# Attention: ScalarE empties the turned rotated q and k and scales the normalised rows; gathering with a place per tile

**Trace summary.** The page is one execution under the profiler, slowest core; times in us unless marked ns, Lnnn a source line. Parts: engine busy times, 40 slices in busy tenths (PEclk is TensorE's granted clock), DMA queues, the critical chain, the costliest instruction groups (busy, mean ns, idle before and its releaser), DMA issues. The chain is left out here.

```text
span 2561.0 us, 45928 instructions
## 1 busy us (share of the span) xinstructions
PE 2042.7 (80%) x14866; PEld 1655.1 (65%) x14867; DVE 1669.2 (65%) x3460; ACT 767.1 (30%) x2343; POOL 1212.9 (47%) x1596
## 2 busy tenths in 40 slices
PE   6999967776899999699988037878759999857776
PEld 5777746766789998688888025656448777533332
DVE  4666648995877767444343557777546676548897
ACT  3444422210411111122111014444335455423332
POOL 2444437985555555444340636555424554403333
PEclk9999969995999999899999568889779999889998
DMA  4222336552543333443332640110040111040111
GB/s 148 75 97 100 116 106 146 131 105 106 184 136 102 102 104 122 134 139 117 125 102 74 203 144 17 42 33 33 34 140 26 58 41 42 34 132 34 49 49 41
DMA packets 117087, 238.38 MB, mean 93 GB/s; under 512 B 12704, under 2 KB 33824, under 8 KB 114944
## 3 DMA queue, kind: packets, MB, share of 16 engines
q1 hardware_dynamic: 97920, 180.56, 21.0%
q0 software_dynamic: 9856, 39.85, 5.0%
q10 hardware_dynamic: 9216, 16.78, 3.2%
HBM read 160.97 MB, written 76.19 MB: 93 GB/s over the span
## 5 line engine op out<-in xcount | busy, mean ns | idle before, releaser
L92 PE MATMUL moes_gu_ps<-moes_xT_hi,moes_wu_hi 128*128 128x256 f32 x704 | 202.6, 288 | 8.4 <-DVE moes_wd_lo L1720 8.4
L93 PE MATMUL moes_gu_ps<-moes_xT_lo,moes_wu_hi 128*128 128x256 f32 x704 | 202.3, 287 | 0.0
L94 PE MATMUL moes_gu_ps<-moes_xT_hi,moes_wu_lo 128*128 128x256 f32 x704 | 202.0, 287 | 0.0
L418 POOL TENSOR_SCALAR cross_p_sb<-cross_p_sb,cross_rsum 128x256 f32<-128x256 f32 x256 | 120.0, 488 | 107.9 <-DVE cross_rsum L808 107.9
L92 PE MATMUL moee_gu_ps<-moee_xT_hi,moee_w_hi 128*128 128x256 f32 x504 | 146.7, 291 | 26.7 <-issue 26.7
L686 ACT ACTIVATE cross_p_sb<-cross_s_ps,cross_nmax 128x256 f32<-128x256 f32 x256 | 118.4, 488 | 155.5 <-DVE cross_nmax L802 155.5
L418 POOL TENSOR_SCALAR mha_p_sb<-mha_p_sb,mha_rsum 128x128 f32<-128x128 f32 (+1 forms) x256 | 104.6, 428 | 125.5 <-DVE mha_rsum L808 125.5
L418 POOL TENSOR_SCALAR gqa_p_sb<-gqa_p_sb,gqa_rsum 128x128 f32<-128x128 f32 (+1 forms) x256 | 118.9, 464 | 74.9 <-DVE gqa_rsum L808 56.4
L686 ACT ACTIVATE mha_p_sb<-mha_s_ps,mha_nmax 128x128 f32<-128x128 f32 (+1 forms) x256 | 104.7, 435 | 155.9 <-DVE mha_nmax L799 155.9
L2227 POOL TENSOR_TENSOR mxf_fine<-mxf_inner,mxf_inverse 128x512 f32<-128x512 f32 x64 | 67.0, 1047 | 174.4 <-DVE mxf_inverse L2388 174.4
L686 ACT ACTIVATE gqa_p_sb<-gqa_s_ps,gqa_nmax 128x128 f32<-128x128 f32 (+1 forms) x256 | 104.7, 435 | 143.6 <-DVE gqa_nmax L799 143.6
(11 more groups left out here) (474 smaller groups left out, 6960.5 us busy)
## 6 DMA issues: line engine op xcount, KB each, us to landing
moee_wraw<-in_moe_experts POOLq DMA_DIRECT2D x24, 768.0 KB, 4.9
sorted_x<-mha_zeros SPq DMA_DIRECT2D x16, 1024.0 KB, 7.7
moes_mx_w<-in_mx_weights SPq DMA_DIRECT2D x48, 256.0 KB, 2.8
moee_x_sb<-sorted_x SPq DMA_DIRECT2D x22, 512.0 KB, 3.9
sorted_y<-moee_o_sb SPq DMA_DIRECT2D x21, 512.0 KB, 3.0
moes_stage<-in_moe_shared SPq DMA_DIRECT2D x11, 768.0 KB, 4.4
convb_strip_hi<-strips ACTq DMA_DIRECT2D x32, 256.0 KB, 3.6
convb_strip_lo<-strips ACTq DMA_DIRECT2D x32, 256.0 KB, 4.1
```

Of the source, the lines that this page charges most:

```text
L92: nc.tensor.matmul(out, lhs[0], rhs[0], start=first, stop=False)
L93: nc.tensor.matmul(out, lhs[0], rhs[1], start=False, stop=False)
L94: return nc.tensor.matmul(out, lhs[1], rhs[0], start=False, stop=last)
L418: last = nc.gpsimd.tensor_scalar(x, x, rsum[:, g % 2, h, tt:tt + 1], out_scale, ALU.mult, ALU.mult)
```

**Starting point.**

| what | before |
|---|---|
| time, median of 3 runs | 2569.11 us (2563.74 to 2571.26) |
| profiled execution's own time | 2562.77 us |
| span of its profile | 2561.0 us |
| TensorE busy | 2042.7 us (80%) |
| VectorE busy | 1669.2 us (65%) |
| ScalarE busy | 767.1 us (30%) |
| GpSimd busy | 1212.9 us (47%) |
| mean granted TensorE clock | 0.905 of full speed |

**Task.**

```python
x = ln(x + mha(x))               # 16 heads of 32, causal
x = ln(x + long_convolution(ctx, ctx, x))
x = ln(x + moe(x))               # 8 experts, top 2, and a gated shared expert
x = ln(x + gqa(x))               # 16 query heads, 4 key heads, rotary, q and k rounded to bf16
x = ln(x + cross_attention(x, ctx))
x = ln(x + mx_ffn(x))            # block-quantised

def ln(x): return (x - mean(x)) / sqrt(var(x) + 1e-5)

# moe: for each token the two chosen experts' rows, weighted, are added to the shared part
out = sum_e cur_e * combine[:, e:e+1] + sigmoid(x @ wg.T) * shared

# gqa rotation, before the scores
or_ = xr * cos - xi * sin;  oi_ = xr * sin + xi * cos
```

**Patch.** In the grouped-query attention ScalarE, and no longer VectorE, copies the turned q (`TQ`) and k (`TK`) from PSUM, under a semaphore of their own; `TQ` moves to the first slot of step 3. The rotation of the first key tile moves from step 3 to the end of step 2. In all three attentions VectorE computes only `shift = -mean * rstd` and ScalarE writes `rstd * r + shift`. The gathering stage is unrolled with a place in SBUF for each of its 16 tiles: no load or gather waits for a buffer, the index copies are gone, shared rows come two tiles to a load, roots are taken for two tiles at a time, and ScalarE writes the normalised rows.

```diff
-                    ([], [("TQ", 0), ("TK", 0), ("N", 1)])]
+                    ([("TQ", 0)], [("TK", 0), ("N", 1)])]
...
                 def scores(g):
...
                     if gqa and g == 0:
-                        pe.wait_ge(job_done, r.count_before(("TK", 0)))
+                        pe.wait_ge(job_copied, r.copied)
...
         @block.scalar
+                def copy_rotated(job):
+                    ps, _ = r.bank(job)
+                    act.wait_ge(job_full, r.count(job))
+                    nc.scalar.activation((qT if job[0] == "TQ" else kT)[:, :, :], ps.bitcast(BF16).rearrange("p (k t) -> p k t", t=T),
+                                         ACT.Copy).then_inc(job_copied, 1)
+
+                def scale_rows():
+                    act.wait_ge(shift_ready, b)
+                    wait(act, y_stored, 16 * b - 16)
+                    for t in range(NT):
+                        last = nc.scalar.activation(y_sb[:, t, :], r_sb[:, t, :], ACT.Identity, bias=shift[:, t:t + 1],
+                                                    scale=rstd[:, t:t + 1])
+                    last.then_inc(y_ready, 1)
...
+                        for job in JOBS[g][p]:
+                            if job[0] == "N" and r.has_x:
+                                split_x(job)
+                            if job[0] in ("TQ", "TK") and r.has_next:
+                                copy_rotated(job)
+                if r.has_prev:
+                    scale_rows()
...
         @block.vector
-                    elif what == "TQ":
-                        last = nc.vector.tensor_copy(qT[:, :, :], ps.bitcast(BF16).rearrange("p (k t) -> p k t", t=T))
-                    elif what == "TK":
-                        last = nc.vector.tensor_copy(kT[:, :, :], ps.bitcast(BF16).rearrange("p (g t) -> p g t", t=T))
                     elif what == "Y":
                         if i == 0:
                             dve.wait_ge(xr_ready, b * NT)
+                            wait(dve, y_ready, b - 1)
...
                     elif stage_of == 3:
                         dve.wait_ge(rstd_ready, b)
-                        wait(dve, y_stored, 16 * b - 16)
-                        for t in range(NT):
-                            last = nc.vector.tensor_scalar(y_sb[:, t, :], r_sb[:, t, :], mv[:, t, 0:1], rstd[:, t:t + 1],
-                                                           ALU.subtract, ALU.mult)
-                        last.then_inc(y_ready, 1)
+                        nc.vector.scalar_tensor_tensor(shift[:, :], mv[:, :, 0], -1.0, rstd[:, :], ALU.mult,
+                                                       ALU.mult).then_inc(shift_ready, 1)
...
                         if rope and (g, n) == (3, 0):
-                            rotate(2)
                             rotate(3)
...
                     if g == 2:
                         layernorm(0)
                         layernorm(1)
+                        if rope:
+                            rotate(2)
```

The gathering stage after the change (its old form is in the kernel above; `mean`, `variance` and `shifts` hold the small operations that their names say):

```diff
+        x_sb = sb("x_sb", [P, N, D], F32)
+        e_sb = [sb(f"e{a}_sb", [P, N, D], F32) for a in range(2)]
...
         @block.sync
+            for m in range(N // 2):
+                sp.dma_start(x_sb[:, 2 * m:2 * m + 2, :], s_rows[m]).then_inc(x_loaded[m], 16)
+            for n in range(N):
                 sp.wait_ge(y_ready, n + 1)
+                sp.dma_start(y_rows[n], e_sb[0][:, n, :]).then_inc(y_stored, 16)
...
         @block.gpsimd
+            def gather(n):
                 for a in range(2):
                     nc.gpsimd.indirect_dma_start(
+                        out=e_sb[a][:, n, :], out_offset=None, in_=sorted_y[0:UNITS * ROWS, :],
+                        in_offset=bass.IndirectOffsetOnAxis(ap=place[a][:, n:n + 1], axis=0)).then_inc(gathered[n], 16)
...
+            LAG = 3
+            for m in range(N // 2 + LAG):
+                if m < N // 2:
+                    gather(2 * m)
+                    gather(2 * m + 1)
+                if m >= LAG:
+                    root(m - LAG)
+
+        @block.scalar
+            for n in range(N):
+                act.wait_ge(shift_ready, n // 2 + 1)
+                nc.scalar.activation(e_sb[0][:, n, :], x_sb[:, n, :], ACT.Identity, bias=shift[:, n:n + 1],
+                                     scale=rstd[:, n:n + 1]).then_inc(y_ready, 1)
...
         @block.vector
+            for n in range(N + 8):
+                if n < N:
+                    dve.wait_ge(x_loaded[n // 2], 16)
+                    dve.wait_ge(gathered[n], 32)
+                    add(0, n, x_sb[:, n, :], first)
+                if 1 <= n <= N:
+                    mean(n - 1)
+                if n < N:
+                    dve.wait_ge(first, n + 1)
+                    add(1, n, x_sb[:, n, :], second)
+                if 2 <= n <= N and n % 2 == 0:
+                    variance(n // 2 - 1)
+                if n >= 9 and n % 2:
+                    shifts((n - 9) // 2)
+                if n < N:
+                    dve.wait_ge(second, n + 1)
+                    nc.vector.bn_stats(stats[:, n, :], x_sb[:, n, :]).then_inc(stat, 1)
```

More of the change, by code:

```diff
@@ L193, in attention @@
         rstd = sb("rstd", [P, NT], F32)
+        shift = sb("shift", [P, NT], F32)
         y_sb = sb("y_sb", [P, NT, D], F32)
@@ L206, in attention @@
         job_hi = sem("job_hi")
-        job_done = sem("job_done")
+        job_done, job_copied = sem("job_done"), sem("job_copied")
         scaled, crossed, rotated = [[sem(f"{n}_{part}") for part in ("q0", "q1", "k0", "k1")] for n in ("scaled", "crossed", "rotated")]
@@ L215, in attention @@
         y_ready, y_stored = sem("y_ready"), sem("y_stored")
-        inverted, mean_ready = sem("inverted"), sem("mean_ready")
+        inverted, mean_ready, shift_ready = sem("inverted"), sem("mean_ready"), sem("shift_ready")
         spare = sem("spare")
@@ L250, in attention, with copied_of @@
         LAST_V = ("KV", 1) if gqa else ("V", 1)
+        def copied_of(jobs):
+            return sum(what in ("TQ", "TK") for what, i in jobs)
         class Round:
@@ L267, in __init__, with wait_done, done, done_before @@
                     self.base = early + (B - 2) * len(STEADY) - 2 + (0 if units else 2)
+                c = copied_of(FIRST)
+                self.copied = ((b + 1) * c if units or has_next else B * c) if c else 0
+                if not units and has_next:
+                    self.done_base = 0
+                elif not has_prev:
+                    self.done_base = len(FIRST) - c
+                elif has_next:
+                    self.done_base = early - 2 * c + (b - 1) * (len(STEADY) - c)
+                else:
+                    self.done_base = early - 2 * c + (B - 2) * (len(STEADY) - c) - 2 + (0 if units else 2)
             def count(self, job):
                 return self.base + self.jobs.index(job) + 1
-            def count_before(self, job):
+            def wait_done(self, eng, n):
+                n = max(n, 0)
+                by_act = copied_of(self.jobs[:n])
+                wait(eng, job_done, self.done_base + n - by_act)
+                if gqa:
+                    wait(eng, job_copied, self.copied + by_act)
+            def done(self, job):
+                n = self.jobs.index(job) + 1
+                return self.done_base + n - copied_of(self.jobs[:n])
+            def done_before(self, job):
                 if isinstance(self.b, int) and self.b <= 1:
@@ L279, in count_before @@
                     before = STEADY
-                return self.base - len(before) + before.index(job) + 1
+                n = before.index(job) + 1
+                return self.done_base + (n - copied_of(before[:n]) - (len(before) - copied_of(before)))
             def count_x(self, job):
@@ L428, in times_sin @@
                     src, dst, heads = (q_sb, qs_sb, H) if part < NT else (k_sb, ks_sb, NG)
-                    pool.wait_ge(job_done, r.count(("Q" if part < NT else "KV", t)))
+                    pool.wait_ge(job_done, r.done(("Q" if part < NT else "KV", t)))
                     x = src[:, t, :].rearrange("p (h r j) -> p h r j", r=2, j=J)
@@ L436, in take_values @@
                 def take_values():
-                    pool.wait_ge(job_done, r.count_before(LAST_V))
+                    pool.wait_ge(job_done, r.done_before(LAST_V))
                     if r.has_prev:
@@ L541, in do @@
                     out, held = r.bank(job)
-                    wait(pe, job_done, r.count(job) - 1 - held)
+                    r.wait_done(pe, r.jobs.index(job) - held)
                     if what in ("V", "QK", "Q", "KV"):
                         if r.units:
-                            pe.wait_ge(job_done, r.base)
+                            r.wait_done(pe, 0)
                         else:
-                            pe.wait_ge(job_done, r.count(("X", i if what == "V" else 1)))
+                            pe.wait_ge(job_done, r.done(("X", i if what == "V" else 1)))
                     if what in ("X", "N"):
@@ L586, in scores @@
```

(85 more changed lines are left out.)

**Estimate beforehand.** Transfers were to bound the gathering stage; in grouped-query attention no engine is full, but VectorE holds up TensorE. Gains of 22, 13 and 6 us sum to 41, shaded to 39: 2530 us, range 2510 to 2552.

**After the run.** Run time went down by 1.3%.

The changed kernel took 2535.72 us (median of 4, 2530.32 to 2540.09) against 2566.43 us before (median of 4): a ratio of 0.9873 with a 95% interval of 0.9852 to 0.9894, so 30.7 us less, faster and clear of noise. The forecast was 2530 us.

The account below looks back on a forecast made before the run.

Parts of the forecast that it names:

- the other two: First and cross attention: only the normalising leaves VectorE, an estimated 0.4 us in each of 14 rounds, 6 us.
- shaded by 2: Whole kernel: the forecast gains sum to 41 us and were lowered to 39 us, giving 2530 us.
- its largest term: Gathering stage: falls from 88 us to 66 us with a place per tile, 22 us less.
- the term of the grouped-query attention: Grouped-query attention: 1.8 us saved in each of seven rounds, 13 us.
- the ring: Gathering stage: VectorE and GpSimd wait for each other, 23.6 us for roots and 9.9 us for a free place.
- the floor: Gathering stage: once the waits go, the transfers stay, 55 us of work for the DMA engines.
- 55 and 8 us: Gathering stage: 55 us of DMA work plus some 8 us for the last tiles and queues not full.
- this step: Last step of a grouped-query round: VectorE holds up TensorE and loses work there; 1.8 us a round, 13 us.
- The other side: Slower kernel, 2589 us: late turned keys and crowded gathers, 35 us lost against 15 won; slower by over 0.3%: 0.04.

**Why the prediction was right in sum, and wrong about the grouped-query attention.**

The main cause of the measured outcome, 30.7 us less, is the gathering stage: in the two profiles it takes 66.3 us in place of 91.2, and with this stage alone exchanged the kernel took 2548.23 us against 2570.22, a ratio of 0.9912. The forecast was 39 us less: 22 from this stage, 13 from the grouped-query attention and 6 from the other two, shaded by 2. It came near because its largest term held; the term of the grouped-query attention nearly all failed to come.

**The gathering stage: the ring was right, the floor was not; 24.9 us where 22 was forecast.** The forecast said that a ring of waits between VectorE and GpSimd sets the stage, that a place for each tile ends it, that the transfers are then the floor, and that the stage would take 66 us. The ring was GpSimd's: a root, a wait for the normalised tile, index copies and the wait for them, two gathers, 5.1 us a tile. With 16 places and nothing else the tile took 4.0 us and the stage 78.1; without the index copies 68.2 us; with ScalarE's scaling and pairs 66.3. So the places were half of it; the index copies and their wait, which the forecast did not count, were 9.9 us. The forecast's floor, 55 us of work for the DMA engines, was not what set the new stage: they are busy for 0.78 of 63 us, 49 us. What sets it is read from the timeline, and no run tested it: 4.4 us from the last store of the experts to the first gather, 45.7 us in which GpSimd issues 32 gathers, and 16.1 us from the last gather to the next layer. The 22 us was reckoned from a window of 88 us; between the issues of the transfers the old stage is 91.2 us. The forecast's terms, 55 and 8 us, add up to 63 and not to the 66 it took, and in its own window (from 1408 us on) the stage took 63 us; with a floor that did not bind, that the number came so near is in part luck.

**The grouped-query attention: this step failed; 13 us were forecast, and 0.7 us came.** The step was that VectorE holds up TensorE in the last step of a round, that it loses the copies of q and k, the normalising and half of the key rotation there, and that 1.8 us a round comes through. That VectorE holds up TensorE there was right: TensorE waits 1.69 us for the rotated keys. Three things were wrong in the rest.

First, the copies and the normalising lay behind the wait that counts. TensorE in the kernel before, in that step (timeline; idle before and its releaser in brackets):

```profile
1637.35 1.57 PE L615 MATMUL gqa_ring_ps<-const_ident,gqa_p_sb 128*128 128x128 f32 x6 [1.84 <-DVE gqa_pT_sb L814]
...
1641.46 1.01 PE L529 MATMUL gqa_job_ps<-const_ident,gqa_k 128*128 128x128 bf16 x8 [1.69 <-DVE gqa_k L791]
1642.50 0.72 PEld L510 LDWEIGHTS gqa_job_ps<-const_ident,gqa_x_sb 128*128 128x128 f32 x4 [0.29 <-DVE gqa_qT L761]
1642.50 1.12 PE L510 MATMUL gqa_job_ps<-const_ident,gqa_x_sb 128*128 128x128 f32 x4
1643.55 1.51 PE L633 MATMUL gqa_ring_ps<-gqa_pT_sb,gqa_v_sb 128*32 128x256 f32 x16
1644.98 0.50 PE L599 MATMUL gqa_s_ps<-gqa_kT,gqa_qT 32*128 32x128 bf16 x4
```

Its long waits come before the keys; once the keys are there it runs from one job to the next, with the copies (1641.79 and 1642.51 us) and the normalising beside it. One short wait was there: TensorE's load of the weights for the next transposes (PEld) came 0.29 us late, behind the copy of q. That much came through: from the turn of the keys (their transpose) to the next scores TensorE took 3.52 us before (1641.46 to 1644.98) and takes 3.23 us after (1657.70 to 1660.93). The rest of the copies and the normalising, over 2 us a round, freed nothing on TensorE that shows. With copies and scaling on ScalarE and the rotation where it had been, the attention took 367.6 us, against 368.0 to 370.1 in the four profiles with the old attention.

Second, half of the instructions of the rotation was not half of its time. Its four instructions took 3.60 us because GpSimd's two residual adds, 2.67 us, ran beside them; two of them elsewhere take 0.73 us, and the two that stayed take 2.83. With the adds moved behind the scaling the two took 0.74 us and the attention 356.7 us. The Trainium skill, "SBUF — State Buffer", section "SBUF: two separate sides", says that a VectorE instruction with two inputs in SBUF and a GpSimd instruction that reads SBUF hold a shared pair of ports in turn, each for a whole instruction. That agrees with the 2.83 us beside the adds; beside GpSimd's scaling of the exponentials, which reads SBUF too, the two rotations of step 2 took 0.73 us and showed no such delay. There it was GpSimd that took longer: its four scalings took 2.31 to 2.33 us with the rotation beside them and 1.92 us with the rotation in step 3.

Third, the 0.73 us came back in full. It was put ahead of the copy of the output and the row maxima that begin step 3, on the same chain of VectorE. From the start of that copy to the end of the rotation VectorE took 7.26 us before (1634.05 to 1641.31) and takes 6.52 us after (1651.03 to 1657.55), and the moved half is 0.73 us. TensorE's wait ahead of the turns of step 3 grew from 1.48 to 2.13 us (timelines, before and, in the round ahead of the one just read, after):

```profile
1634.96 0.55 PE L615 MATMUL gqa_ring_ps<-const_ident,gqa_p_sb 128*128 128x128 f32 x3 [1.48 <-DVE gqa_oT_lo L822]
```

```profile
1610.14 0.62 PE L645 MATMUL gqa_ring_ps<-const_ident,gqa_p_sb 128*128 128x128 f32 x3 [2.13 <-DVE gqa_oT_lo L871]
```

From the first scores of step 3 to the turn of the keys TensorE took 9.57 us before (1631.89 to 1641.46) and takes 9.47 us after (1648.23 to 1657.70), so nearly nothing was won there. With the moved half put back the attention took 367.6 us, as much as with the spreading.

Then there is the clock. In the changed kernel rounds of 39.8 to 39.9 us and of 41.8 to 42.0 us stand side by side (from one turn of the keys to the next), where they had been 40.8 to 41.1 us. In the long ones TensorE comes out of the waits of the last step with its clock at half and keeps it for the next round's first projections: that first step took 12.2 us at a mean grant of 0.80, and 10.1 us at 0.97 in the round after it. Before, first steps of the steady rounds took 10.0 to 10.4 us at 0.92 to 0.93. That it is the earlier start of TensorE's waits which tips it is argued from the traces and was not tested by itself; with the moved half put back, first steps took 10.2 to 11.1 us at 0.95 to 0.88.

**The other two attentions: 6 us forecast, 5.7 us in the pair of profiles.** Here the normalising seems to lie ahead of what TensorE waits for; no run tested it alone. Over the four profiles with the old attention the first attention took 370.6 us and the cross attention 414.7 us, over the three with the new one 365.2 and 412.8: 7.3 us. In the first attention TensorE's waits for VectorE's copies of the output fell in 200 us from 8.2 to 4.6 us, while those for ScalarE's copies grew from 1.1 to 2.9 us (waits: us in total, times, longest; the kernel before, then after):

```profile
PE mha_ring_ps L615 <- DVE mha_oT_lo L822: 8.2, 10, 1.0
...
PE mha_ring_ps L633 <- ACT mha_pT_sb L696: 1.1, 1, 1.1
```

```profile
PE mha_ring_ps L645 <- DVE mha_oT_lo L871: 4.6, 8, 0.8
PE mha_ring_ps L645 <- DVE mha_pT_sb L863: 3.9, 2, 1.9
PE mha_ring_ps L663 <- ACT mha_pT_sb L726: 2.9, 2, 1.5
```

Why the first attention gains more a round than the cross attention stays open.

**The other side.** ScalarE coming late to the turned keys was the way to a slower kernel. It needs 1.02 us where VectorE needed 0.69, and TensorE spends that time on the transposes and values between; no wait of TensorE for these copies shows among its waits in the two rounds from 1619.3 to 1700.9 us. The gathers, queued at once, did slow one another at first, with 0.95 of the DMA engines busy in the first 16 us: a gather took 4.6 us to land in the median where it had taken 3.6, and the loads of the shared part, now of two tiles each, 9.6 us where those of one tile had taken 3.0. That costs at the start, and the stage is shorter all the same.

**What to carry to other kernels.**

An engine that is busy for most of a step holds up another only with what lies ahead of the wait that ends last; before moving work off it, find the last instruction for which the bottleneck waits, and count only what lies before that one. When an instruction takes a multiple of the time it takes elsewhere in the same kernel (here 2.83 us and 0.73 us), look at what the other engines run in the same window before spreading it: moving GpSimd's adds away was worth 10.6 us here, and moving half of the instructions nothing that showed. In a ring over several engines more buffers take away only the wait for a buffer, 13.1 us here; the issuing engine's own small copies and their waits were another 9.9 us.

**What the hardware showed that was not expected.**

Two VectorE instructions of 128x256 with two inputs in SBUF took 2.83 us beside GpSimd's two-input adds and 0.73 to 0.74 us without them. ScalarE needed 1.02 to 1.05 us for a copy of 128x1024 bf16 from PSUM that VectorE did in 0.65 to 0.69, and 0.80 us for a scaled and shifted 128x512 tile in the gathering stage that took VectorE 0.55: the change lengthens these operations and gains only where VectorE was waited for. GpSimd's scalings of the exponentials took 0.4 us longer with the two rotations beside them, which took no longer themselves. And a wait of TensorE that began 0.7 us earlier went with rounds that differ by 2 us, with its granted clock in a first step at 0.80 in one and 0.97 in the next.
